# Four-layer transformer kernel on Trainium2: another order of loads, fills and first steps at the opening of the program

## The chip, the cores and the metric

One core of a Trainium2 chip runs the whole program. The metric is the device time of one execution in microseconds (us). The kernel before was run three times: 3911.30, 3908.62 and 3911.24 us, median 3911.24 us. One more execution was profiled; its own time is given below beside its span.

## The reference, cut to what matters

The input is `x` of 32 sequences x 256 tokens x 128 features, float32. Four layers follow each other, each a sum of an attention block and a feed-forward block on the normalised input:

```python
xn = layernorm(x)
x = x + L0_attn(xn) + L0_ffn(xn)    # 16 heads; L0_ffn: rmsnorm, attention over the heads of a token, gated experts
xn = layernorm(x)
x = x + L1_attn(xn) + L1_ffn(xn)    # rotary, causal; gated unit with int32 weights / 127
xn = layernorm(x)
x = x + L2_attn(xn) + L2_ffn(xn)    # rotary; top-2 of 8 experts and a shared one
xn = layernorm(x)
x = x + L3_attn(xn) + L3_ffn(xn)    # rotary, causal; one of 8 experts for each sequence
```

The first block of layer 0 that the change touches is `layernorm`, and inside `L0_ffn` the two folds of weights, `Wdown @ Wup` (scaled by `gamma1`) and `We` (scaled by `gamma2`).

## The kernel before

A batch is one sequence: 256 tokens as two blocks of 128 partitions. Each layer passes over 32 batches; the layers overlap at their borders. Every engine has a program of its own (`sync_program`, `tensor_program`, `scalar_program`, `vector_program`, `gpsimd_program`), and they meet in semaphores only. The order of the work on each engine is written out by hand: a string of words for each layer (`ORDER` for TensorE, `SYNC_ORDER`, `SCALAR_ORDER`, `VECTOR_ORDER`, `GPSIMD_ORDER`). A word is an action, and each action works on a batch some steps ahead of the step it stands in: `load` 4, `stats`, `rstd` and `norm` 3, `A0` to `A3`, `high`, `rest` 2. `begin` is called once ahead of a layer's words.

A batch of layer 0 goes through these steps. ScalarE issues the load of `x` (L781). VectorE takes mean and variance (`ln_stats`, L967 and L972). GpSimd makes the factors of both norms and the normalised `xn` (`rstd` L1292 to L1306, `norm` L1314). TensorE transposes it (`A0`, L521), and ScalarE copies the result to `xnT` (L791). Then come queries and keys (`A1`), the token's own q, k and v (`A3`) and the values (`A2`). Queries and keys are split in three bfloat16 parts (ScalarE L802 and L809, VectorE L1005, GpSimd L1333), and 18 small transfers on SyncE's queue place them in the rows of the stacks `QS` and `KS` (L420, L421), on which the score matmuls run. GpSimd also multiplies q by k for the attention over heads (`products0`, `products1`, L1346), which VectorE sums (L1096).

Ahead of all this stands the opening, which the change rewrites. Before the change it is as follows.

- SyncE issues five loads in this order: the weights of layer 0 as one transfer (L407), those of layer 1 as two (L404, L405), the float32 constants (L412) and the constants that become bfloat16 (L413, into a part of `g`). ScalarE's own queue issues the first batch of `x` (L781), and the second once the first has landed.
- GpSimd clears `V`, then fills each `KS` with 1.0 and each `QS` with 0.0 as bfloat16, one after the other, and writes the ones into `V` (L1271 to L1280).
- VectorE waits for both constants, casts the second to bfloat16 (L939), and then runs `prepare`: it scales `qkv2`, `gate` and `experts` (L949 to L951), waits for TensorE's product of `down` and `up`, and scales that (L953, L954). Only then come the statistics of batch 0.
- TensorE waits for both constants, for all of GpSimd's fills and for the cast before its first matmul; then it waits for the weights:

```python
pe.wait_ge(consts_loaded, 2 * DMA)
pe.wait_ge(cleared, 2 * STACKS + 3)
pe.wait_ge(constb_ready, 1)
```

- GpSimd's `begin` of layer 0 waits for `prepared`, that is, for the last operation of `prepare` (L954), ahead of `rstd` of batch 0.

`DMA` is 16, what one transfer adds to its semaphore, and `STACKS` is 3.

Of the kernel before, what the change touches and what calls it, by code (L numbers as in the profile page):

```python
# [48 lines left out]
LAG = 0.25  # L49
FIRST_CHUNK, CHUNKS = 2, 8  # L50
# [9 lines left out]
def columns(fields):  # L60
# [57 lines left out]
    "O0 M0 F1 rest A3 M1 M2 F3 mix0 gate M3 finish M4 mix1 M5 scores0 stats M6 scores1 softmax_in M7 T0 "  # L118
# [99 lines left out]
def build(nc, x_in_dram, weights_dram, ints_dram, const_dram, constb_dram, out_dram, layers=LAYERS):  # L218
    with ExitStack() as ctx:
# [82 lines left out]
        B.staged = B.g[:, 0:3, :].rearrange("p a t -> p (a t)")[:, 0:CONSTB_N]  # L302

        consts_loaded = sem("consts_loaded")
        cleared = sem("cleared")
        constb_ready = sem("constb_ready")
# [7 lines left out]
        for l in range(layers):  # L314
# [36 lines left out]
            if l == 0:  # L351
                L.sv_ready, L.r_ready = sem(q + "sv_ready"), sem(q + "r_ready")
# [30 lines left out]
        sync_program(nc, block, B, layer_state, read, dram, const, w_sb, xres, consts_loaded, w_loaded)  # L383
        tensor_program(nc, block, B, layer_state, ring, ring_at, tile_full, tile_read, pOZ, pY, c, ident, identb, cb, consts_loaded, cleared, constb_ready, w_loaded, read)
        scalar_program(nc, block, B, layer_state, full, read, dram, xres, pOZ)
        vector_program(nc, block, B, layer_state, full, read, c, w_loaded, consts_loaded, constb, constb_ready)
# [10 lines left out]
def sync_program(nc, block, B, layer_state, read, dram, const, w_sb, xres, consts_loaded, w_loaded):  # L397
# [91 lines left out]
def tensor_program(nc, block, B, layer_state, ring, ring_at, tile_full, tile_read, pOZ, pY, c, ident, identb, cb, consts_loaded, cleared, constb_ready, w_loaded, read):  # L489
    @block.tensor  # L490
    def _(pe):
        pe.wait_ge(consts_loaded, 2 * DMA)
        pe.wait_ge(cleared, 2 * STACKS + 3)
        pe.wait_ge(constb_ready, 1)

        def layer(L):
# [125 lines left out]
            def stage_f0(n, p, s, k):  # L622
# [99 lines left out]
            def begin():  # L722
                if l == 0:
# [26 lines left out]
class Chain:  # L750
# [7 lines left out]
    def __call__(self, instruction, constants=None):  # L758
# [3 lines left out]
        if constants is not None:  # L762
            self.engine.wait_ge(constants, 2 * DMA)
# [3 lines left out]
def scalar_program(nc, block, B, layer_state, full, read, dram, xres, pOZ):  # L767
    @block.scalar
    def _(act):
        def layer(L):  # L770
            l = L.l

            def load(m, p, s):
# [134 lines left out]
            def choice_exp(m, p, s):  # L908
# [5 lines left out]
                "oz": (0, lambda m, p, s: sums_out(m)), "on": (-1, lambda m, p, s: normalised(m)),  # L914
# [20 lines left out]
def vector_program(nc, block, B, layer_state, full, read, c, w_loaded, consts_loaded, constb, constb_ready):  # L935
# [623 lines left out]
```

## Time and profile before

| | |
|---|---|
| three runs | 3908.62 to 3911.30 us, median 3911.24 us |
| the profiled execution, its own time | 3908.83 us |
| its span | 3907.0 us |
| TensorE matmuls busy | 3417.6 us, 87% |
| VectorE busy | 2729.6 us, 70% |
| ScalarE busy | 1939.7 us, 50% |
| GpSimd busy | 1391.1 us, 36% |

The span is what the profile covers, 1.8 us less than the execution's own time. Shares of busy time are means over four layers with different limits, and say little of the first forty microseconds, which are 1% of the span. Those are read from the timeline: the instructions in order of time, each with its start, its duration, and how long its engine had been idle before it and what ended that. PE is TensorE (PEld its weight loads), DVE VectorE, ACT ScalarE, POOL GpSimd, SP SyncE; a q behind the name marks the engine's sequencer issuing a transfer.

### The profile page before, as it was taken

How to read it: one execution, taken by the hardware profiler on the slowest of the kernel's cores; microseconds unless marked ns; L12 is line 12 of the kernel's file. 1: busy time of each engine (PE TensorE's matmuls, PEld its weight loads, DVE VectorE, ACT ScalarE, POOL GpSimd, SP SyncE). 2: the span in 40 equal slices, each digit the busy share in tenths (PEclk: the TensorE clock that was granted, in tenths of full speed). 3: DMA queues.
4: the chain of work that ended last, by engine and by line, in shares of the span. 5: the costliest groups of instructions: out<-in, count | busy, mean ns of one | idle time of the engine just before them, and what ended most of it. 6: DMA issues, size and time to landing. Idle time of an engine off the chain costs nothing. (4 is left out here: it accounts for less than half of the span.)

```text
span 3907.0 us, 76939 instructions
## 1 busy us (share of the span) xinstructions
PE 3417.6 (87%) x28932; PEld 2516.9 (64%) x28932; DVE 2729.6 (70%) x5417; ACT 1939.7 (50%) x3201; POOL 1391.1 (36%) x1677
## 2 busy tenths in 40 slices
PE   3788878787879999999899999999999998999998
PEld 1555555455556777776677777777777776777776
DVE  5777777777766666666667667667666666777775
ACT  1555545555445555555444444444444444666665
POOL 8878878888751121211110010110110012222221
PEclk8999999999889999999999999999999999999999
DMA  2111111111112332222111111111111112222221
GB/s 83 41 38 44 46 46 45 39 41 44 46 34 71 90 83 70 66 72 63 46 41 47 42 49 37 34 39 35 34 41 33 33 32 58 74 73 73 74 75 47
DMA packets 369985, 202.99 MB, mean 52 GB/s; under 512 B 26960, under 2 KB 367056, under 8 KB 369488
## 3 DMA queue, kind: packets, MB, share of 16 engines
q1 hardware_dynamic: 347088, 181.29, 16.9%
q10 hardware_dynamic: 22528, 16.79, 1.5%
q8 instruction: 231, 3.78, 0.4%
q14 instruction: 138, 1.13, 0.1%
HBM read 28.10 MB, written 16.78 MB: 11 GB/s over the span
## 5 line engine op out<-in xcount | busy, mean ns | idle before, releaser
L1084 DVE TENSOR_REDUCE nm<-ring 128x4 f32<-128x1024 f32 (+1 forms) x896 | 1089.2, 1219 | 337.5 <-PE ring L507 322.1
L828 ACT ACTIVATE prob<-ring 128x1024 f32<-128x1024 f32 x896 | 909.1, 1031 | 682.6 <-PE ring L507 672.3
L507 PE MATMUL ring<-QS,KS 128*128 128x256 bf16 (+1 forms) x4096 | 591.0, 260 | 74.3 <-DVE acc L1135 29.8
L507 PE MATMUL ring<-KS,QS 126*128 126x256 bf16 x4096 | 608.2, 264 | 51.3 <-DVE nm L1084 20.8
L507 PE MATMUL ring<-xnT,w_even 128*128 128x256 f32 x2176 | 522.9, 387 | 32.4 <-DVE nm L1084 19.2
L507 PE MATMUL ring<-constb_sb 128*128 128x256 bf16 x2048 | 479.1, 275 | 27.1 <-DVE nm L1084 13.4
L507 PEld LDWEIGHTS ring<-QS,KS 128*128 128x128 bf16 x4096 | 354.1, 98 | 223.4 <-issue 73.8
L507 PEld LDWEIGHTS ring<-KS,QS 126*128 126x128 bf16 x4096 | 365.4, 100 | 196.3 <-issue 53.6
L507 PE MATMUL pOZ<-prob,V 128*32 128x256 f32 (+1 forms) x8192 | 482.2, 358 | 2.6 <-ACT prob L828 2.6
L507 PEld LDWEIGHTS ring<-xnT,w_even 128*128 128x128 f32 x2176 | 399.8, 192 | 106.6 <-DVE nm L1084 28.1
L1333 POOL TENSOR_TENSOR parts<-res,parts 128x512 bf16<-128x512 f32 x128 | 148.4, 1159 | 642.7 <-ACT parts L809 642.7
L879 ACT ACTIVATE sg<-ring 128x512 f32<-128x512 f32 x320 | 176.8, 552 | 329.0 <-PE ring L507 328.6
L1322 POOL TENSOR_TENSOR xb<-x,w_even 128x256 f32<-128x256 f32 x64 | 46.3, 724 | 808.1 <-DVE xo L1221 771.9
L1183 DVE TENSOR_TENSOR g<-ring,sg 128x512 f32<-128x512 f32 (+1 forms) x256 | 168.0, 656 | 231.0 <-ACT sg L879 231.0
L507 PEld LDWEIGHTS pOZ<-prob,V 128*32 128x32 f32 x8192 | 210.3, 109 | 161.2 <-issue 77.8
L1292 POOL TENSOR_SCALAR ve<-mv 128x2 f32<-128x2 f32 x128 | 29.2, 228 | 723.6 <-issue 719.4
L507 PEld LDWEIGHTS ring<-constb_sb 128*128 128x128 bf16 x2048 | 178.3, 97 | 148.7 <-DVE nm L1084 55.3
L507 PEld LDWEIGHTS ring<-w_even,g 128*128 128x128 f32 x2048 | 236.2, 194 | 21.3 <-issue 13.2
L507 PE MATMUL ring<-w_even,g 128*128 128x128 f32 x2048 | 248.4, 280 | 0.0
L507 PE MATMUL ring<-w_even,sg 128*128 128x512 f32 (+2 forms) x512 | 171.6, 455 | 82.0 <-DVE nm L1084 41.3
L507 PE MATMUL ring<-xnT,w_odd 128*128 128x256 f32 (+1 forms) x832 | 208.9, 382 | 1.3 <-ACT xnT L791 1.3
L1314 POOL TENSOR_SCALAR xn<-x,mv,rstd 128x128 f32<-128x128 f32 x256 | 202.3, 798 | 15.9 <-issue 15.9
(176 smaller groups left out, 5253.3 us busy)
## 6 DMA issues: line engine op xcount, KB each, us to landing
QS<-parts SPq DMA_DIRECT2D x1152, 64.0 KB
KS<-parts SPq DMA_DIRECT2D x1152, 64.0 KB
xres<-xo SPq DMA_DIRECT2D x96, 128.0 KB, 1.9
x<-xres ACTq DMA_DIRECT2D x96, 128.0 KB, 2.0
x<-x_dram ACTq DMA_DIRECT2D x32, 128.0 KB, 2.1
QS<-nmT SPq DMA_DIRECT2D x256, 8.0 KB, 1.8
out_dram<-xo SPq DMA_DIRECT2D x32, 128.0 KB, 2.0
w_even<-w_dram SPq DMA_DIRECT2D x4, 505.0 KB, 3.7
```

The lines of the kernel that those rows point to most:

```text
L507: return pe.matmul(out, lhsT, rhs, start=start, stop=stop, skip_group_check=loose)
L828: act.activation(B.prob[:, k % PROBS, :], tile[:, :], ACT.Exp, scale=SCALE).then_inc(done, 1)
L879: act.activation(B.sg[:, k % 2, 0:width], tile[:, 0:width], ACT.Silu).then_inc(L.gated, 1)
L1084: dve.tensor_reduce(B.nm[:, b, h0:h0 + heads], tile[:, :].rearrange("p (h k) -> p h k", k=keys), AX.X, ALU.max, negate=True).then_inc(done, 1)
L1183: dve.tensor_tensor(g, tile[:, BANK:BANK + width], B.sg[:, k % 2, 0:width], ALU.mult).then_inc(done, 1)
L1292: pool.tensor_scalar(B.ve[:, :], B.mv[:, :, 1], 1e-5, None, ALU.add).then_inc(L.ln_var, 1)
L1314: t = pool.tensor_scalar(B.xn[:, p, b * D:(b + 1) * D], B.x[:, s, b * D:(b + 1) * D], B.mv[:, b, 0:1], B.rstd[:, b:b + 1], ALU.subtract, A ...
L1322: t = pool.tensor_tensor(B.xb[:, s, :], B.x[:, s, :], w("bo"), ALU.add)
L1333: pool.tensor_tensor(B.parts[:, q, :, 2, :], B.res[:, :, :], B.parts[:, q, :, 1, :], ALU.subtract)\
```

## The change

- **Loads.** SyncE issues the float32 constants first, then the weights of layer 0 in two transfers, all but `experts` and then `experts`, then the second constants (into `wsel` and not `g`), then the weights of layer 1.
- **Fills.** `KS` is filled by VectorE and `QS` by GpSimd, each as float32 words over the same bytes, half as many elements; GpSimd clears `V` and writes its ones first. `ONE_ONE` is the float32 whose bits are two bfloat16 ones.
- **Order.** VectorE takes the statistics of batch 0 ahead of `prepare`, which moves to a word `late` behind `stats`. ScalarE gets a word `late` too, behind `load`: it scales `experts` by `g2` and casts the second constants.
- **Waits.** TensorE's first matmul waits for the float32 constants and the first part of the weights alone. The fills are awaited by SyncE ahead of its first stack transfer; the cast by TensorE at layer 1; the scaled experts by TensorE at `F4`. GpSimd waits for `prepared` at `base` of batch 0 and no longer ahead of `rstd`.

The diff, cut to its core:

```diff
+ONE_ONE = 1.0 + 0x3F80 / 2.0 ** 23
 SCALAR_ORDER = [
-    "A0 F0 high load on E0 middle ...",
+    "A0 F0 high load late on E0 middle ...",
 VECTOR_ORDER = [
-    "O0 M0 F1 rest ... scores0 stats M6 ...",
+    "O0 M0 F1 rest ... scores0 stats late M6 ...",
...
 sync_program
-                sp.dma_start(w_sb[0][:, 0:WEIGHTS[0][1]], dram.w[0]).then_inc(w_loaded[0], DMA)
-
+                a, b = WEIGHTS[0][0]["experts"]
+                sp.dma_start(w_sb[0][:, 0:a], dram.w[0][:, 0:a]).then_inc(w_loaded[0], DMA)
+                sp.dma_start(w_sb[0][:, a:b], dram.w[0][:, a:b]).then_inc(layer_state[0].experts_loaded, DMA)
+
+        sp.dma_start(const[:, :], dram.const).then_inc(consts_loaded, DMA)
         load_weights(0)
+        sp.dma_start(B.staged, dram.constb).then_inc(constb_loaded, DMA)
         if len(layer_state) > 1:
             load_weights(1)
-        sp.dma_start(const[:, :], dram.const).then_inc(consts_loaded, DMA)
-        sp.dma_start(B.staged, dram.constb).then_inc(consts_loaded, DMA)
...
             def stack(m, p, t):
 
+                if l == 0 and m == 0:
+                    sp.wait_ge(cleared, STACKS + 3)
+                    sp.wait_ge(ks_cleared, STACKS)
...
 tensor_program
-        pe.wait_ge(consts_loaded, 2 * DMA)
-        pe.wait_ge(cleared, 2 * STACKS + 3)
-        pe.wait_ge(constb_ready, 1)
+        pe.wait_ge(consts_loaded, DMA)
...
+                if k == 4 and n == 0:
+                    pe.wait_ge(L.experts_scaled, 1)
...
+                if l == 1:
+                    pe.wait_ge(constb_ready, 1)
...
 scalar_program
+            def late(m, p, s):
+
+                if m == 0:
+                    act.wait_ge(w_loaded[0], DMA)
+                    act.wait_ge(L.experts_loaded, DMA)
+                    act.activation(L.w("experts"), L.w("experts"), ACT.Copy, scale=L.w("g2")).then_inc(L.experts_scaled, 1)
+                    act.wait_ge(constb_loaded, DMA)
+                    act.activation(constb[:, :], B.staged, ACT.Copy).then_inc(constb_ready, 1)
+                    act.wait_ge(cleared, 3)
...
 vector_program
-        dve.wait_ge(consts_loaded, 2 * DMA)
-        dve.tensor_copy(constb[:, :], B.staged).then_inc(constb_ready, 1)
+        for i in range(STACKS):
+            dve.memset(B.KS[i][:, :, :].rearrange("p h t -> p (h t)").bitcast(F32), ONE_ONE).then_inc(ks_cleared, 1)
...
-                    dve.tensor_scalar(w("experts"), w("experts"), g2, None, ALU.mult)
...
-            return by_word(l, prepare, actions)
+            return by_word(l, prepare if l > 0 else lambda: None, actions)
...
 gpsimd_program
-        for i in range(STACKS):
-            pool.wait_ge(cleared, 2 * i + 1)
-            pool.memset(B.KS[i][:, :, :], 1.0).then_inc(cleared, 1)
-            pool.wait_ge(cleared, 2 * i + 2)
-            pool.memset(B.QS[i][:, :, :], 0.0).then_inc(cleared, 1)
-        pool.wait_ge(cleared, 2 * STACKS + 1)
+        pool.wait_ge(cleared, 1)
         for s in range(2):
...
             pool.memset(ones, 1.0).then_inc(cleared, 1)
-        pool.wait_ge(cleared, 2 * STACKS + 3)
-        pool.wait_ge(consts_loaded, 2 * DMA)
+        for i in range(STACKS):
+            pool.memset(B.QS[i][:, :, :].rearrange("p h t -> p (h t)").bitcast(F32), 0.0).then_inc(cleared, 1)
+        pool.wait_ge(consts_loaded, DMA)
...
             def base(m, p, s):
 
                 pool.wait_ge(L.xn_ready, m + 1)
+                if m == 0:
+                    pool.wait_ge(L.prepared, 2 if l == 0 else 1)
...
-            return by_word(l, lambda: pool.wait_ge(L.prepared, 2 if l == 0 else 1), actions)
+            return by_word(l, lambda: None, actions)
```

The order in which the instructions now stand, at three places. A row is an instruction with its line, what it writes and reads, its shape, and the semaphores it waits for.

VectorE, from the start of the program to the split of batch 0's queries and keys (`res`), before:

```order
L939 CAST constb_sb<-g 128x640 [waits consts_loaded]
L949 TENSOR_SCALAR w_even<-w_even 128x128 [waits w_loaded0]
L950 TENSOR_SCALAR w_even<-w_even 128x8
L951 TENSOR_SCALAR w_even<-w_even 128x1024
L953 TENSOR_SCALAR w_even<-ring,w_even 128x256 [waits L0_prepared]
L954 TENSOR_TENSOR w_even<-ring,w_even 128x256
L967 BN_STATS stats<-x 128x6 [waits L0_x_loaded]
L967 BN_STATS stats<-x 128x6
L972 BN_AGGR mv<-stats 128x2 [waits L0_ln_stats,consts_loaded]
L972 BN_AGGR mv<-stats 128x2
L1005 TENSOR_TENSOR res<-ring,parts 128x512 [waits L0_hi_ready,tile_full1]
```

and now:

```order
L960 MEMSET KS 128x2048 x3
L987 BN_STATS stats<-x 128x6 [waits L0_x_loaded]
L987 BN_STATS stats<-x 128x6
L992 BN_AGGR mv<-stats 128x2 [waits L0_ln_stats,consts_loaded]
L992 BN_AGGR mv<-stats 128x2
L970 TENSOR_SCALAR w_even<-w_even 128x128 [waits w_loaded0]
L971 TENSOR_SCALAR w_even<-w_even 128x8
L973 TENSOR_SCALAR w_even<-ring,w_even 128x256 [waits L0_prepared]
L974 TENSOR_TENSOR w_even<-ring,w_even 128x256
L1025 TENSOR_TENSOR res<-ring,parts 128x512 [waits L0_hi_ready,tile_full1]
```

The statistics have moved ahead of the four scalings, the cast and the scaling of `experts` (128x1024) are gone from this engine, and three fills stand first.

GpSimd, from the start to the normalised batch 0, before:

```order
L1271 MEMSET V 128x2048
L1274 MEMSET KS 128x4096 [waits cleared]
L1276 MEMSET QS 128x4096 [waits cleared]
L1274 MEMSET KS 128x4096 [waits cleared]
L1276 MEMSET QS 128x4096 [waits cleared]
L1274 MEMSET KS 128x4096 [waits cleared]
L1276 MEMSET QS 128x4096 [waits cleared]
L1280 MEMSET V 128x32 [waits cleared]
L1280 MEMSET V 128x32
L1292 ISA
L1292 TENSOR_SCALAR ve<-mv 128x2 [waits consts_loaded,L0_prepared,L0_ln_stats,cleared]
L1295 TENSOR_TENSOR rstd<-ve,const_sb 128x2 [waits L0_ln_var]
```

and now:

```order
L1291 MEMSET V 128x2048
L1295 MEMSET V 128x32 [waits cleared]
L1295 MEMSET V 128x32
L1297 MEMSET QS 128x2048 x3
L1308 ISA
L1308 TENSOR_SCALAR ve<-mv 128x2 [waits L0_ln_stats,consts_loaded]
L1311 TENSOR_TENSOR rstd<-ve,const_sb 128x2 [waits L0_ln_var]
```

Six fills of 4096 elements have become three of 2048, and the first operation on the statistics no longer waits for `prepared`.

SyncE's queue, from the start to the first stack transfer, before:

```order
L407 DMA w_even<-w_dram 128x3986
L404 DMA w_odd<-w_dram 128x1796
L405 DMA w_odd<-ints_dram 128x1152
L412 DMA const_sb<-const_dram 128x268
L413 DMA g<-constb_dram 128x640
L420 DMA QS<-parts 8x16x256 [waits L0_hi_ready]
```

and now:

```order
L415 DMA const_sb<-const_dram 128x268
L412 DMA w_even<-w_dram 128x2962
L413 DMA w_even<-w_dram 128x1024
L417 DMA wsel<-constb_dram 128x640
L408 DMA w_odd<-w_dram 128x1796
L409 DMA w_odd<-ints_dram 128x1152
L426 DMA QS<-parts 8x16x256 [waits L0_hi_ready,ks_cleared,cleared]
```

There are six loads in place of five, with the small one first and layer 1's last, and the first stack transfer waits for the fills as well.

## Rows read from the trace of the kernel before

**Rows 1.** The page: the span, and busy tenths of GpSimd in 40 slices.
```profile
span 3907.0 us, 76939 instructions
...
POOL 8878878888751121211110010110110012222221
```

**Rows 2.** Timeline, 0 to 36 us: start, duration, engine, line, operation [idle before <-releaser].
```profile
0.72 1.80 POOL L1271 MEMSET V<- 128x2048 f32 x1 [0.29 <-POOLq L1555]
0.72 0.39 SPq L407 DMA_DIRECT2D w_even<-w_dram  x1
0.73 11.61 ACTq L781 DMA_DIRECT2D x<-x_dram  x2
1.18 0.41 SPq L404 DMA_DIRECT2D w_odd<-w_dram  x1
...
2.58 3.52 POOL L1274 MEMSET KS<- 128x4096 bf16 x1
...
12.37 1.28 ACT L791 ACT_TABLE_LOAD   x1 [12.37 <-DMA x<-x_dram]
...
14.42 2.73 DVE L939 CAST constb_sb<-g 128x640 bf16<-128x640 f32 x1 [14.42 <-DMA g<-constb_dram]
16.86 3.74 POOL L1274 MEMSET KS<- 128x4096 bf16 x1
17.07 3.61 DVE L949 TENSOR_SCALAR w_even<-w_even 128x128 f32<-128x128 f32 x1
...
20.60 0.63 DVE L951 TENSOR_SCALAR w_even<-w_even 128x1024 f32<-128x1024 f32 x1
...
25.05 2.04 PE L507 MATMUL ring<-w_even 128*128 128x256 f32 x4 [25.05 <-POOL V L1280]
...
27.53 0.41 DVE L954 TENSOR_TENSOR w_even<-ring,w_even 128x256 f32<-128x256 f32 x1
27.86 0.48 DVE L967 BATCH_NORM_STATS2 stats<-x 128x6 f32<-128x128 f32 x2
28.44 0.25 DVE L972 BATCH_NORM_AGGREGATE mv<-stats 128x2 f32<-128x6 f32 x2
28.90 0.23 POOL L1292 TENSOR_SCALAR ve<-mv 128x2 f32<-128x2 f32 x1 [3.95 <-DVE mv L972]
...
31.68 1.58 POOL L1314 TENSOR_SCALAR xn<-x,mv,rstd 128x128 f32<-128x128 f32 x2
...
33.41 0.66 PE L521 MATMUL ring<-const_sb,xn 128*128 128x128 f32 x2 [6.32 <-POOL xn L1314]
34.10 0.38 ACT L791 ACTIVATE xnT<-ring 128x256 f32<-128x256 f32 x1 [20.45 <-PE ring L521]
```

**Rows 3.** Transfers issued in 0 to 14 us: queue, size, us from issue to landing.
```profile
w_even<-w_dram SPq DMA_DIRECT2D x1, 1993.0 KB, 8.6
w_odd<-w_dram SPq DMA_DIRECT2D x1, 898.0 KB, 10.3
```

**Rows 4.** The same in 0 to 3 us, with the first load of x alone.
```profile
x<-x_dram ACTq DMA_DIRECT2D x1, 128.0 KB, 11.2
```

**Rows 5.** DMA queues in 3 to 6 us (q1 SyncE's, q10 ScalarE's): packets, MB, share.
```profile
q1 hardware_dynamic: 74, 1.18, 93.6%
q10 hardware_dynamic: 61, 0.03, 3.5%
```

**Rows 6.** Windows, 4 to 10 us: busy of each engine, granted clock, DMA share, GB/s.
```profile
4.00:10.00 6.00, 0.00 (x0) 0.00 (x0) 0.00 (x0) 0.00 (x0) 5.88 (x3) 1.00 0.98 407
```

**Rows 7.** Groups by line, 0 to 60 us: count, busy us, mean ns, idle before.
```profile
L1096 DVE TENSOR_REDUCE qk<-g 128x256 f32<-128x2048 f32 x1 | 2.3, 2285 | 5.4 <-POOL g L1346 5.4
```

**Rows 8.** The same over the whole span, shapes apart.
```profile
L828 ACT ACTIVATE prob<-ring 128x1024 f32<-128x1024 f32 x896 | 909.1, 1031 | 682.6 <-PE ring L507 672.3 <-DMA x<-x_dram 1.4
```

**Rows 9.** Timeline of TensorE from 43 us: the transposes of batch 1.
```profile
54.13 0.69 PE L521 MATMUL ring<-const_sb,xn 128*128 128x128 f32 x2 [15.45 <-POOL xn L1314]
```

**Rows 10.** Windows, 1880 to 1920 us, columns as in rows 6.
```profile
1880.00:1920.00 40.00, 29.87 (x218) 22.09 (x216) 23.73 (x60) 12.86 (x19) 6.87 (x10) 0.83 0.24 68
```

More of the change, by code:

```diff
@@ L117 @@
 VECTOR_ORDER = [
-    "O0 M0 F1 rest A3 M1 M2 F3 mix0 gate M3 finish M4 mix1 M5 scores0 stats M6 scores1 softmax_in M7 T0 "
+    "O0 M0 F1 rest A3 M1 M2 F3 mix0 gate M3 finish M4 mix1 M5 scores0 stats late M6 scores1 softmax_in M7 T0 "
     "softmax_out",
@@ L382, in build @@
         dram.const, dram.constb = const_dram, constb_dram
[L383 to L386, printed above, removed]
+        sync_program(nc, block, B, layer_state, read, dram, const, w_sb, xres, consts_loaded, constb_loaded, w_loaded, cleared, ks_cleared)
+        tensor_program(nc, block, B, layer_state, ring, ring_at, tile_full, tile_read, pOZ, pY, c, ident, identb, cb, consts_loaded, constb_ready, w_loaded, read)
+        scalar_program(nc, block, B, layer_state, full, read, dram, xres, pOZ, w_loaded, constb, constb_loaded, constb_ready, cleared)
+        vector_program(nc, block, B, layer_state, full, read, c, w_loaded, consts_loaded, ks_cleared)
         gpsimd_program(nc, block, B, layer_state, read, c, consts_loaded, cleared, w_loaded)
@@ L394, in slot_rows, with sync_program @@
     return slice(first, first + 4 * HD, 4)
-def sync_program(nc, block, B, layer_state, read, dram, const, w_sb, xres, consts_loaded, w_loaded):
+def sync_program(nc, block, B, layer_state, read, dram, const, w_sb, xres, consts_loaded, constb_loaded, w_loaded, cleared, ks_cleared):
     @block.sync
@@ L762, in __call__, with scalar_program @@
         if constants is not None:
-            self.engine.wait_ge(constants, 2 * DMA)
+            self.engine.wait_ge(constants, DMA)
         self.engine.wait_ge(self.sem, self.m * self.per + self.i)
-def scalar_program(nc, block, B, layer_state, full, read, dram, xres, pOZ):
+def scalar_program(nc, block, B, layer_state, full, read, dram, xres, pOZ, w_loaded, constb, constb_loaded, constb_ready, cleared):
     @block.scalar
@@ L931, in _, with vector_program @@
         along(SCALAR_ORDER, [layer(L) for L in layer_state])
-def vector_program(nc, block, B, layer_state, full, read, c, w_loaded, consts_loaded, constb, constb_ready):
+def vector_program(nc, block, B, layer_state, full, read, c, w_loaded, consts_loaded, ks_cleared):
     @block.vector
     def _(dve):
-        dve.wait_ge(consts_loaded, 2 * DMA)
-        dve.tensor_copy(constb[:, :], B.staged).then_inc(constb_ready, 1)
+        for i in range(STACKS):
+            dve.memset(B.KS[i][:, :, :].rearrange("p h t -> p (h t)").bitcast(F32), ONE_ONE).then_inc(ks_cleared, 1)
         def layer(L):
@@ L968, in ln_stats @@
                 t.then_inc(L.ln_stats, 1)
-                dve.wait_ge(consts_loaded, 2 * DMA)
+                dve.wait_ge(consts_loaded, DMA)
                 dve.wait_ge(L.ln_stats, 2 * m + 1)
@@ L1239, in layer @@
             actions = {
-                "stats": (3, ln_stats), "A1": (2, rotate), "rest": (2, remainder), "A2": (2, values_in),
+                "stats": (3, ln_stats), "late": (3, lambda m, p, s: prepare() if m == 0 else None), "A1": (2, rotate), "rest": (2, remainder), "A2": (2, values_in),
                 "A3": (2, token_qkv), "T0": (1, max_low), "O0": (-1, lambda m, p, s: normalise(m)),
@@ L1288, in rstd @@
             def rstd(m, q, s):
-                pool.wait_ge(consts_loaded, 2 * DMA)
+                pool.wait_ge(consts_loaded, DMA)
                 pool.wait_ge(L.ln_stats, 2 * m + 2)
@@ L1301, in rstd @@
                     pool.tensor_tensor(B.sv[:, 1, :], B.sv[:, 1, :], B.mv[:, :, 1], ALU.mult).then_inc(L.sv_ready, 1)
-                    pool.wait_ge(consts_loaded, 2 * DMA)
+                    pool.wait_ge(consts_loaded, DMA)
                     pool.wait_ge(L.sv_ready, 3 * m + 2)
@@ L1308, in norm @@
             def norm(m, p, s):
-                pool.wait_ge(consts_loaded, 2 * DMA)
+                pool.wait_ge(consts_loaded, DMA)
                 pool.wait_ge(L.rstd_ready, m + 1)
@@ L1375, in choose @@
             def choose(m, q, s):
-                pool.wait_ge(consts_loaded, 2 * DMA)
+                pool.wait_ge(consts_loaded, DMA)
                 pool.wait_ge(L.choice_ready, m + 1)
```

9 lines of the change are left out of this document (6 added, 3 removed), and 2 rows, old and new, of the table SCALAR_ORDER.

## The prediction, made before the changed kernel was run

> **What bounds the kernel now.** I read the page first, then the timeline of the first 36 us, then the transfers, and last what follows the opening.
>
> The page says how large the question is [rows 1]: the span is 3907.0 us, and GpSimd is busy 7 to 8 tenths of the first ten slices, which is layer 0. A head start at the opening is kept only if nothing in the layers behind it runs to a time of its own.
>
> The timeline shows what holds the opening [rows 2]. TensorE's first matmul starts at 25.05 us, and its releaser is GpSimd's last write into `V`: one fill of 1.80 us and six of 3.5 to 4.0 us fill the time to there. All inputs had landed long before, the last of them at 14.42 us, where the cast on VectorE was released. Behind the fills stands a serial chain: four matmuls (2.04 us), two scalings on VectorE, statistics at 27.86, GpSimd's `ve` at 28.90, `xn`, the transposes at 33.41, `xnT` at 34.10. TensorE stands idle meanwhile.
>
> The chain goes on behind that. The transposes of batch 1 wait for GpSimd's `xn` again, until 54.13 [rows 9], since GpSimd has the products of batch 0 to make first. So the fill of the pipeline is a chain of computed results, and it moves as a whole with the first transposes. The only work there that could run to a time of its own is the load of the second `x`, which is looked at below. I therefore cost the change by one number: how much earlier than 33.41 us the transposes of batch 0 start.
>
> **The change part by part.**
>
> *Transfers.* With all loads in flight the transfers move 407 GB/s [rows 6], that is 407 KB a us. The weights of layer 0 (1993 KB) landed at 0.72 + 8.6 = 9.3 us, those of layer 1 (898 KB more) at 1.18 + 10.3 = 11.5 us [rows 2, 3], which is the same rate. Now 134 KB of constants and 2962 x 128 x 4 bytes = 1481 KB of weights stand in front, 378 KB less: 0.9 us earlier, and 0.4 us later for one more issue ahead of it (0.39 us each in rows 2). That gives 8.8 us. The experts (512 KB) follow 1.3 us behind, at 10.1, and the second constants (320 KB) at 10.9.
>
> *The load of x.* This is the term that decides, and no row shows it in the new order. Before, it landed at 0.73 + 11.2 = 11.9 us [rows 2, 4], though it is only 128 KB. The reason is in the packets: in 3 to 6 us SyncE's queue moved 74 of 16 KB, which is one partition's row of weights, and ScalarE's 61 of 0.5 KB [rows 5]. They take turns nearly one for one, and `x` has 256 pieces against 128 rows in each of SyncE's transfers. So `x` has to sit through about two transfers' rows whatever their size. It had missed the first rows, passed the rest of layer 0's weights and all of layer 1's, and landed 0.4 us behind these. In the new order the same turns are the first weights, the experts and a few rows of the second constants. I take 10.3 us, just behind the experts. The ends are 8.8 (with the first weights) and 11.9 (as before).
>
> *Fills.* GpSimd: `V` in 1.80 us, and three of 2048 float32 elements, the size of `V`, in 1.80 us each. They end at 0.72 + 7.4 = 8.1 us. VectorE's fill of 2048 elements is in no row. The nearest are a reduction that reads 2048 elements, 2.29 us [rows 7], and the scaling of 1024 elements, 0.63 us [rows 2], so 1.3 for 2048. I take the slower, being one element at a time: 0.72 + 3 x 2.29 = 7.6 us. Both engines are free before `x` is there, so the fills cost nothing. Without this cover each us by which they end behind 10.3 would count in full. They are awaited by SyncE's queue, whose first stack transfer came behind 37 us before and now comes near 20.
>
> *Statistics first.* From the first statistics to the transposes the chain took 33.41 - 27.86 = 5.55 us [rows 2], and nothing in it changes. `rstd` no longer waits for the scaled weights. With `x` at 10.3 the statistics start at 10.35 and the transposes at **15.9 us**. What VectorE leaves out (cast, experts) was under the fills and counts no more by itself.
>
> *Weights beside it.* The weights land at 8.8, and the four matmuls take 2.04 us: 10.9. VectorE has ended its statistics at 11.2, then scales twice (under 0.63 us each once no fill holds it), and the last two take 0.81 (27.13 to 27.94). That is 13.3 us at the latest, and TensorE wants it at 15.9. Hidden, by 2.6 us.
>
> *ScalarE.* It waits for the experts until 10.1, then a table load of 1.28 [rows 2], a copy of 1024 elements (1.03, as the exponentials of that size [rows 8]), a cast of 640 (0.65, estimated from the same row), and the issue of the second `x` (about 0.4). It is free near 13.6. Behind it stands the copy to `xnT`, due at 16.6. Hidden, by 3 us. The second `x` then lands near 16 or, at a load's worst 11.2 us, at 25. It is wanted near 47 - 17.5 = 29.5.
>
> *The waits* at `F4`, at `base` and at layer 1 stand for things made before 14 us and cost nothing.
>
> **Sum.** 33.41 - 15.9 = **17.5 us** earlier. The profiled execution took 3908.83 us, so it would take 3891.3. The median of the runs stands 2.4 us above the profiled one; from there it is **3893.7 us**, which I give. About 0.2% (7.8 us) is what a measurement of this kernel can tell from no change.
>
> **Rivals.**
>
> *VectorE's fills are held by GpSimd's* (chance 0.10). Rows 2 show such a hold. The cast took 2.73 us and ended just as GpSimd began its next fill at 16.86; the scaling of 128 elements then took 3.61 us and ended with that fill, where 1024 elements behind it took 0.63. Against it stands that both held operations read memory, and a fill does not. If VectorE's fills wait, they follow at 8.1 and end between 8.1 + 3 x 1.3 = 12.0 and 8.1 + 6.9 = 15.0 us. The statistics then start 1.7 to 4.7 us later than forecast: 3895.4 to 3898.4 us. The Trainium skill (SBUF — State Buffer, Who interferes with whom) says that a VectorE operation outside the two-port modes with at most one input from SBUF does not contend with GpSimd; by it this rival falls, and no row here has such a fill.
>
> *x stays as late as before* (0.05). Were the delay one of the whole burst and not of turns, it would land at 11.9: 1.6 us lost, 3895.3 us.
>
> *x gets through early* (0.08). If a turn let several pieces of 512 bytes pass, `x` would land with or ahead of the first weights. The statistics would start behind GpSimd's fills at 8.1, the transposes at 13.7, and the weights path (10.9 + 0.6 + 0.6 + 0.8 = 12.9) would be just met: 19.7 us gained, 3891.5 us. Rows 5 speak against it, with 61 pieces beside 74 rows. The Trainium skill (DMA: Bandwidth & Descriptors, Queues, rings and completion order) says that an engine drains a whole packet, typically 9 to 17 descriptors, before it switches queues. By that `x` would need one or two turns and come early also before the change, which rows 4 do not show.
>
> *The lead is given back* (0.04). If something behind the opening waited for a time and not for a result, the same slack would open there. A load or a clock could do that. The loads of layer 1's weights stand last but end by some 14.5 us, as all 4 MB did before. I find no such wait, and it would read 3904 to 3911 us.
>
> *Slower, by the clock* (0.03). Behind layer 0, where TensorE is the bound, the granted clock dips at the borders of layers. One such stretch reads 0.83 over 40 us [rows 10], that is 13.6 us at 1.2 GHz in place of 2.4, worth up to 6.8 us. The change shifts all that TensorE does in time, and I cannot exclude that the dips fall otherwise. One more stretch costs up to 6.8 us and leaves a gain of 10.7. The sign turns with the third, and slower by 0.2% takes four: 3893.7 + 27.2 = 3920.9 us. The first part of a run is too little of a cause for that, so I leave it a small chance.
>
> **How the numbers follow.** The forecast has 0.70. The range starts below the early case, 3891.5 less the 2.4 us by which runs differ: 3889. It ends above the late end of the held fills: 3898.4 and 1.4, near 3900. That leaves out the last two rivals. Faster by over 0.2% is 0.70 + 0.10 + 0.05 + 0.08 = 0.93, within 0.2% 0.04, slower 0.03.
>
> **What would show it.** The timeline of the changed kernel should have three fills of about 2.2 us on VectorE and three of 1.8 us on GpSimd beside each other, none much longer. The first matmul should start at 8.9 with the weights as its releaser, and the statistics near 10.3 with the load of `x`. The transposes of batch 0 should start near 15.9, and those of batch 1 near 54.1 - 17.5 = 36.6. ScalarE's `late` should end before 16. Fills of over 3 us on VectorE would make the first rival right; statistics near 8 or near 12 the load's rivals. If the transposes of batch 1 moved by 17.5 and the end by less than 10, the sum would be right and the lead lost behind it, and the windows by layer would say where.

## The result, and the profile after

The changed kernel takes 3884.56 us (median of 6 runs, 3882.99 to 3893.87). The kernel before, run beside it, takes 3908.51 us (median of 6, 3905.75 to 3911.30). The ratio is 0.9942, 95% interval 0.9929 to 0.9955. The change gains 23.9 us where 17.5 were forecast, and ends below the range's low end of 3889. The profiled execution took 3884.82 us over a span of 3883.0.

The timeline of the opening, in the columns of rows 2:

```profile
0.72 1.80 POOL L1291 MEMSET V<- 128x2048 f32 x1 [0.29 <-POOLq L1573]
...
1.22 1.76 DVE L960 MEMSET KS<- 128x2048 f32 x1 [1.22 <-PEq L1573]
...
2.70 5.29 POOL L1297 MEMSET QS<- 128x2048 f32 x3
...
5.50 1.76 DVE L960 MEMSET KS<- 128x2048 f32 x1 [0.38 <-issue]
7.18 0.42 DVE L987 BATCH_NORM_STATS2 stats<-x 128x6 f32<-128x128 f32 x2
...
7.79 2.04 PE L514 MATMUL ring<-w_even 128*128 128x256 f32 x4 [7.79 <-DMA w_even<-w_dram]
...
9.03 1.28 ACT L802 ACT_TABLE_LOAD   x1 [9.03 <-DMA w_even<-w_dram]
...
10.27 0.41 DVE L974 TENSOR_TENSOR w_even<-ring,w_even 128x256 f32<-128x256 f32 x1
10.33 1.15 ACT L802 ACTIVATE w_even<-w_even 128x1024 f32<-128x1024 f32 x1
10.96 1.59 POOL L1330 TENSOR_SCALAR xn<-x,mv,rstd 128x128 f32<-128x128 f32 x2
11.38 0.72 ACT L804 ACTIVATE constb_sb<-wsel 128x640 bf16<-128x640 f32 x1
...
12.69 0.66 PE L528 MATMUL ring<-const_sb,xn 128*128 128x128 f32 x2 [2.86 <-POOL xn L1330]
13.39 0.38 ACT L812 ACTIVATE xnT<-ring 128x256 f32<-128x256 f32 x1 [1.29 <-PE ring L528]
```

This answers to rows 2. The fills now stand beside each other and end at 7.26 us (VectorE) and 7.99 us (GpSimd), where GpSimd's alone ran to 25. The statistics start at 7.18 us, behind VectorE's last fill and not behind the load of `x`. TensorE's weight matmuls start with their weights at 7.8, and the scalings behind them end at 10.7, before `xn` is there at 12.55. The transposes of batch 0 start at 12.69 us, 20.72 us before the 33.41 of rows 2; a start at 15.9 was forecast. From the first statistics to the transposes it is 5.51 us (5.55 forecast), so the whole difference of 3.2 us lies in when the statistics start. ScalarE's `late` (9.0 to 12.1) ends 1.3 us ahead of the copy to `xnT`.

The transfers in 1 to 3 us, queues (q1 SyncE's, q10 ScalarE's; packets, MB, share) and then issues with us to landing:

```profile
q1 hardware_dynamic: 150, 0.21, 54.2%
q10 hardware_dynamic: 197, 0.10, 16.2%
...
w_even<-w_dram SPq DMA_DIRECT2D x1, 1481.0 KB, 6.5
...
const_sb<-const_dram SPq DMA_DIRECT2D x1, 134.0 KB, 2.6
x<-x_dram ACTq DMA_DIRECT2D x1, 128.0 KB, 2.9
```

The queues in 2.4 to 2.8 us, and then in 2.8 to 3.4 us:

```profile
q1 hardware_dynamic: 85, 0.08, 59.2%
q10 hardware_dynamic: 88, 0.05, 37.1%
...
q1 hardware_dynamic: 27, 0.20, 103.1%
q10 hardware_dynamic: 184, 0.09, 48.8%
```

Here is the term that was missed. `x` landed 2.9 us after its issue, at 3.6 us, where rows 4 had 11.2. Between 1 and 3 us SyncE's queue moved 150 packets with 0.21 MB, most of them the constants' rows of 1 KB, and ScalarE's 197, nearly all of 0.5 KB. The finer windows show two stretches. Up to 2.8 us `x` takes turns with SyncE's packets nearly one for one, 88 beside 85. From 2.8 to 3.4 us the other 184 pass beside 27, nearly seven to one, and those 27 with their 0.20 MB include the first weight rows of 12 KB.

TensorE's timeline at batch 1:

```profile
33.42 0.69 PE L528 MATMUL ring<-const_sb,xn 128*128 128x128 f32 x2 [15.37 <-POOL xn L1330]
```

In rows 9 it stood at 54.13: the fill of the pipeline has moved by 20.71 us, as a whole. The span fell by 24.0, so 3.3 us of the gain in this pair of profiles come from behind it. The table below puts 3.0 of them in batches 1 to 25.

### The profile page after: what moved, and what is told of

It is laid out like the page before. It is cut to its first block and busy times, and to the rows that moved or that the text cites. A ratio compares the mean times of both kernels' runs of the same rounds, so it can differ in the third digit from the quotient of the medians.

```text
span 3883.0 us, 76944 instructions
## 1 busy us (share of the span) xinstructions
PE 3414.1 (88%) x28932; PEld 2514.4 (65%) x28932; DVE 2727.5 (70%) x5418; ACT 1942.8 (50%) x3203; POOL 1376.0 (35%) x1674
## 5 line engine op out<-in xcount | busy, mean ns | idle before, releaser
L514 PE MATMUL ring<-KS,QS 126*128 126x256 bf16 x4096 | 607.7, 264 | 51.3 <-DVE nm L1104 20.7
```

The costliest lines, as they stand in the source:

```text
L514: return pe.matmul(out, lhsT, rhs, start=start, stop=stop, skip_group_check=loose)
```

## Experiments

Each kernel has one profile and at least five timed executions beside the kernel before; the changed kernel has two such sets. Since the openings turned out exact and the ends did not, this table cuts every profile at the same places. They are starts of instructions in its timeline: the transposes' first weight load, and the last sum of batches 0, 25 and 31 of layer 0 (L1221 of the kernel before, L1241 of the changed one). In brackets stands how many of the batches 1 to 25 took over 35 us. The kernels are those of the sections below.

```
kernel            transposes  to end of  batches   batches    from there   span
                  of batch 0  batch 0    1 to 25   26 to 31   to the end
before               33.37      98.0     866.4 (4)   202.9      2706.3    3907.0
b_loads              33.40      99.7     867.4 (5)   206.1      2706.7    3913.3
b_fills              23.37      98.0     860.7 (2)   205.6      2706.2    3893.9
a_stats_behind       16.37      98.1     863.4 (3)   202.3      2706.1    3886.3
a_fills_one          17.83      98.7     860.7 (2)   202.2      2706.4    3885.9
a_consts_behind      14.72     101.6     860.8 (2)   202.2      2706.4    3885.7
changed kernel       12.66      98.0     863.4 (3)   202.7      2706.2    3883.0
a_again              12.66     100.7     863.5 (3)   206.3      2706.4    3889.6
a_early               9.51     103.9     866.1 (4)   206.0      2706.6    3892.1
b_busy               33.38      99.1     853.6 (1)   204.2      2708.3    3898.6
a_busy               12.65      98.2     853.2 (1)   204.4      2708.2    3876.6
a_best               10.26      99.9     854.5 (2)   202.0      2706.2    3872.9
a_late_last          10.46     100.8     853.2 (1)   202.3      2706.4    3873.2
```

The first column is set by each kernel's opening. The fifth, 2.7 ms of work, repeats to 0.6 us but for `b_busy` and `a_busy` (2 us more; `a_best` and `a_late_last`, with the same added matmuls, do not have it, and it stays open). The rest of what scatters lies in layer 0.

### The load of x: constants behind the weights

```diff
-        sp.dma_start(const[:, :], dram.const).then_inc(consts_loaded, DMA)
         load_weights(0)
+        sp.dma_start(const[:, :], dram.const).then_inc(consts_loaded, DMA)
```

> The changed kernel with the float32 constants loaded behind the weights of layer 0. Theory (turns): x came at 4.1 us since only constants' rows of 1 KB stood beside it while its 16 turns passed; with rows of 12 KB first it misses the first, takes turns with the rest and with the experts' rows, and lands at 9 to 10.5 us, as was forecast for the change itself. The transposes of batch 0 start at 14.5 to 16.0 us in place of 12.7, the span grows by 2 to 3 us. Rival (x is early because it is issued beside a small transfer of any kind, or since the burst is shorter): it still lands near 4 us and the statistics' second half waits for the constants, until 8 to 9 us.

The load of `x` in 0 to 3 us, the queues in 3 to 6 us, and the timeline:

```profile
x<-x_dram ACTq DMA_DIRECT2D x1, 128.0 KB, 8.4
```

```profile
q1 hardware_dynamic: 96, 1.14, 90.8%
q10 hardware_dynamic: 88, 0.05, 5.7%
```

```profile
9.19 0.49 DVE L987 BATCH_NORM_STATS2 stats<-x 128x6 f32<-128x128 f32 x2 [1.92 <-DMA x<-x_dram]
...
14.75 0.66 PE L528 MATMUL ring<-const_sb,xn 128*128 128x128 f32 x2 [3.29 <-POOL xn L1330]
```

`x` now lands at 0.73 + 8.4 = 9.1 us, the statistics wait for it until 9.19, and the transposes start at 14.75, 2.1 us later. The forecast's picture of turns fits this order: in 3 to 6 us 88 pieces of `x` passed beside 96 rows of 12 KB, and `x` landed within the 9 to 10.5 us expected. So the place of the constants decides when `x` lands. The turns alone do not explain why it is as early as 3.6 us with the constants in front, since its last 184 packets did not pass one by one. The median was 3892.84 us, ratio 0.9956 (0.9943 to 0.9970). That is 8.3 us above the changed kernel's 3884.56 and 5.2 above the 3887.66 of its second set, more than the 2.1 us of the opening; its single runs lie 10.7 us apart, and the rest has no cause shown.

### The kernel before with the loads alone

```diff
+        sp.dma_start(const[:, :], dram.const).then_inc(consts_loaded, DMA)
         load_weights(0)
+        sp.dma_start(B.staged, dram.constb).then_inc(consts_loaded, DMA)
         if len(layer_state) > 1:
             load_weights(1)
-        sp.dma_start(const[:, :], dram.const).then_inc(consts_loaded, DMA)
-        sp.dma_start(B.staged, dram.constb).then_inc(consts_loaded, DMA)
```

> The kernel before with the loads alone in the new order (float32 constants, weights of layer 0 as one transfer, second constants, weights of layer 1). All theories: GpSimd's fills still end near 25 us, so the first matmul stays at 25.0 and the transposes of batch 0 near 33.4; the cast starts earlier, near 11. No change of the span beyond one long batch (2.6 us). Turns: x lands at 4 us here too.

`x` landed 2.9 us after its issue here too (11.2 in rows 4), with only the loads changed, and the cast started at 10.37 in place of 14.42. The two stretches are there as well: 86 of its packets beside 82 in 2.4 to 2.8 us, then 170 beside 17 in 2.8 to 3.4. The transposes stayed at 33.43. Ratio 1.0002 (0.9993 to 1.0012): no difference. Its span is 6.3 us longer than before's with the same opening, though, and the table shows where: 1.7 in the first batch, 1.0 in the next 25, 3.2 in the last six. That was more than the one long batch expected, and the first sign that the 3.3 us above need no cause in the change.

### The kernel before with the fills alone

```diff
+        for i in range(STACKS):
+            dve.memset(B.KS[i]...bitcast(F32), ONE_ONE).then_inc(ks_cleared, 1)
         dve.wait_ge(consts_loaded, 2 * DMA)
...
-            pool.memset(B.KS[i][:, :, :], 1.0).then_inc(cleared, 1)
-            pool.memset(B.QS[i][:, :, :], 0.0).then_inc(cleared, 1)
+            pool.memset(B.QS[i]...bitcast(F32), 0.0).then_inc(cleared, 1)
```

> The kernel before with the fills alone as in the change (GpSimd and VectorE, float32), still awaited by TensorE; loads and order as before. Theory: the fills end near 8 us and no longer bound; the last load does, at 14.4 us, with the cast (0.35 us once nothing holds it) and TensorE's matmuls behind it. Statistics near 17.8, transposes of batch 0 near 23.4, that is 10.0 us of the 20.7; the other 10.7 come from loads, order and waits together, though the loads alone gave nothing. Rival (the fills are the whole of it): 18 us or more.

The timeline:

```profile
14.29 0.49 DVE L944 CAST constb_sb<-g 128x640 bf16<-128x640 f32 x1 [7.02 <-DMA g<-constb_dram]
...
17.85 0.48 DVE L972 BATCH_NORM_STATS2 stats<-x 128x6 f32<-128x128 f32 x2
...
23.41 0.66 PE L524 MATMUL ring<-const_sb,xn 128*128 128x128 f32 x2 [6.32 <-POOL xn L1316]
```

The cast starts when its load lands, at 14.29 us, takes 0.49 in place of the 2.73 of rows 2, and the chain behind it is the old one: transposes at 23.41, 10.0 us of the 20.7. The loads alone gave nothing and the fills alone half. That the rest needs the loads, the order and the waits together is an argument and not shown: no run takes two of the three, and none takes the waits alone. Median 3896.92 us, ratio 0.9973 (0.9963 to 0.9984); the medians differ by 10.2 us.

### The changed kernel with statistics behind the weights

```diff
-    "... scores0 stats late M6 ..."
+    "... scores0 late stats M6 ..."
```

> The changed kernel with the statistics of batch 0 behind the scaled weights again on VectorE. Theory: they start once the last scaling ends, at 10.7 us in place of 7.2, and the transposes of batch 0 follow 5.5 us behind, at 16.2 in place of 12.7: 3.5 us lost in the opening. Span 3.5 us longer within one long batch (2.6 us).

```profile
10.51 0.41 DVE L974 TENSOR_TENSOR w_even<-ring,w_even 128x256 f32<-128x256 f32 x1
...
10.84 0.48 DVE L987 BATCH_NORM_STATS2 stats<-x 128x6 f32<-128x128 f32 x2
...
16.40 0.66 PE L528 MATMUL ring<-const_sb,xn 128*128 128x128 f32 x2 [6.32 <-POOL xn L1330]
```

The statistics start as the last scaling ends, at 10.84, and the transposes at 16.40: 3.7 us lost in the opening, and a span 3.3 longer. Median 3888.09 us, ratio 0.9953 (0.9940 to 0.9967).

### The changed kernel with all fills on GpSimd

```diff
-        for i in range(STACKS):
-            dve.memset(B.KS[i]...bitcast(F32), ONE_ONE).then_inc(ks_cleared, 1)
...
             pool.memset(B.QS[i]...bitcast(F32), 0.0).then_inc(cleared, 1)
+            pool.memset(B.KS[i]...bitcast(F32), ONE_ONE).then_inc(ks_cleared, 1)
```

> The changed kernel with all six float32 fills on GpSimd. Theory: they end at 2.8 + 6 x 1.77 = 13.4 us, and GpSimd's first step on the statistics starts there and not at 8.2; transposes at 17.8 to 17.9 in place of 12.7: 5.2 us lost. VectorE takes the statistics as soon as x is there, near 4.2 us, which shows directly when x came. Rival (the fills' split costs nothing since GpSimd alone would be in time): no loss.

```profile
3.67 0.49 DVE L985 BATCH_NORM_STATS2 stats<-x 128x6 f32<-128x128 f32 x2 [3.67 <-DMA x<-x_dram]
...
7.65 2.15 DVE L968 TENSOR_SCALAR w_even<-w_even 128x128 f32<-128x128 f32 x1 [3.14 <-DMA w_even<-w_dram]
...
7.85 1.96 DVE L969 TENSOR_SCALAR w_even<-w_even 128x8 f32<-128x8 f32 x1
...
9.66 1.90 POOL L1295 MEMSET QS<- 128x2048 f32 x1
...
13.36 0.23 POOL L1307 TENSOR_SCALAR ve<-mv 128x2 f32<-128x2 f32 x1
...
17.86 0.66 PE L528 MATMUL ring<-const_sb,xn 128*128 128x128 f32 x2 [8.06 <-POOL xn L1329]
```

With VectorE free, its statistics start at 3.67 us, as soon as `x` is there. GpSimd's fills end at 13.3 and its `ve` starts at 13.36: transposes at 17.86, 5.2 us lost. The span is only 2.9 us longer, as this profile has one long batch fewer. The rows also settle the forecast's first rival. VectorE's scalings beside GpSimd's fills took 2.15 and 1.96 us (0.26 and 0.23 in the changed kernel, as GpSimd's ended), so the hold of rows 2 is there. Yet in the changed kernel VectorE's fills took 1.76 us each with GpSimd's beside them and were not held. By the Trainium skill (SBUF — State Buffer, Who interferes with whom) only VectorE operations of certain modes or with two inputs contend; the rows agree for a fill, which has none. Median 3891.55 us, ratio 0.9965 (0.9951 to 0.9979).

### The changed kernel once more

> The changed kernel once more, unchanged, to see what its own runs differ by. Theory (clock): the opening repeats to 0.1 us (transposes of batch 0 near 12.7), and what differs between two profiles is which batches of layer 0 are long (36.8 us in place of 34.2) and how long the fill of the pipeline takes to the end of batch 0 (98.0 to 101.5 us); the span moves by these. Its median against the kernel before falls between 18 and 25 us. Rival (the extra 3.3 us belong to the change): it stands again at 23.5 to 24.5 us.

The edit is none. The transposes of batch 0 start at 12.69 us again, and the span is 3889.6, 6.6 us longer. By the table, 2.7 us arise before the end of batch 0, 0.1 in the next 25 batches and 3.6 in the last six. The way in which `x` passes is less regular: 123 of its packets beside 63 in 2.4 to 2.8 us, then 131 beside 17 to 3.4. The median was 3887.66 us, and in that set of runs the kernels stood 19.5 us apart by medians and 20.7 by means (22.7 by means in the first set). So a difference of 3.3 us beyond the opening is within what layer 0 scatters by. In the first pair of profiles 3.0 us of it are one long batch fewer (3 for 4 in the table).

### What makes batches long: TensorE kept busy in its pause

The windows of two neighbouring batches of the changed kernel, 455.7 to 489.9 us and 489.9 to 526.7 (columns: stretch, length, busy us of PE, PEld, DVE, ACT, POOL, granted clock, DMA share, GB/s):

```profile
455.70:489.90 34.20, 27.30 (x206) 17.73 (x206) 27.10 (x39) 17.85 (x42) 28.30 (x33) 0.95 0.16 43
489.90:526.70 36.80, 29.87 (x206) 19.35 (x206) 27.25 (x39) 17.93 (x42) 29.47 (x34) 0.86 0.16 44
```

They do the same 206 matmuls, one in 34.20 us and one in 36.80. VectorE and ScalarE are busy alike; TensorE is busy 2.6 us more, at a clock of 0.86 and not 0.95. The projections of the shorter batch and of the longer one, in TensorE's timeline:

```profile
475.96 1.03 PE L514 MATMUL ring<-xnT,w_even 128*128 128x256 f32 x4
476.82 1.45 PE L514 MATMUL ring<-w_even,xnT 128*128 128x384 f32 x4
```

```profile
510.63 1.91 PE L514 MATMUL ring<-xnT,w_even 128*128 128x256 f32 x4
512.34 2.76 PE L514 MATMUL ring<-w_even,xnT 128*128 128x384 f32 x4
```

The same matmuls take 1.03 + 1.45 us in one and 1.91 + 2.76 in the other. Ahead of them TensorE pauses in every batch for the maxima, 67.4 us in all over the 23 batches between 200 and 1000 us (the value behind the last bar; the other columns are those of rows 7):

```profile
L570 PE MATMUL ring<-const_sb,nm 128*16 128x128 f32 x46 | 13.4, 395 | 67.4 <-issue 67.4
```

The row gives "issue" as the releaser; that the pause is for the maxima is read from the order of the work, and the same row of `a_busy` below names them. The clock falls within that pause and comes back while TensorE is busy again. Windows of the changed kernel, the first two of the shorter batch, the third of the longer:

```profile
472.00:474.00 2.00, 2.00 (x11) 1.65 (x10) 1.48 (x4) 1.03 (x3) 0.00 (x0) 0.50 0.00 0
476.00:478.00 2.00, 2.00 (x10) 1.43 (x9) 1.78 (x7) 0.60 (x1) 2.00 (x2) 1.00 0.00 0
510.00:512.00 2.00, 2.00 (x8) 1.73 (x8) 1.68 (x6) 0.00 (x0) 2.00 (x3) 0.50 0.00 0
```

0.50 is 1.2 GHz. In the shorter batch the clock is back before the projections, in the longer one it stays low over them. By the two windows above, 0.95 over 34.2 us is 3.4 us at half the clock, and 0.86 over 36.8 us is 10.3. So I filled the pause, in the kernel before (`b_busy`) and in the changed one (`a_busy`):

```diff
             def stage_t(m, q, s, k):
+                if l == 0:
+                    tile, filled = take(m, "T", 0)
+                    for i in range(16):
+                        mm(tile[:, 0:S], B.QS[s][0:KM, 0, 0:P], B.KS[s][0:KM, 0, 0:S])
                 for slot, i in last.items():
...
+                if l > 0:
-                tile, filled = take(m, "T", 0)
+                    tile, filled = take(m, "T", 0)
```

> The kernel before, with 16 matmuls of no use (128x256, bf16, into the tile that the transposes of the maxima then overwrite) ahead of TensorE's wait for the maxima in each batch of layer 0. Theory (clock): in layer 0 TensorE pauses some 4 us there in each batch, the granted clock falls to 1.2 GHz behind the pause for 3.4 us (10.2 us in some batches), and a long fall costs its batch 2.6 us. With the pause filled, layer 0 shows no low clock from batch 1 on, no batch of 36.8 us, and the span falls by 4 to 5 x 2.6 = 10 to 13 us, more if the short falls cost too. Rival (the fall is not what makes these batches long): the clock changes and the long batches stay, the span falls by under 3 us, or rises by the matmuls if they stand in the way.

> The changed kernel with the same 16 matmuls. Theory (the part of the gain beyond the opening's 20.7 us is one long fall of the clock fewer in layer 0): with no long batch in either, the spans of this and of the kernel before with the same matmuls differ by 20.7 us, within 0.5. Rival (something else in the change gives 3.3 us): they differ by 24 us. It should be the fastest of the four.

The same group of instructions in `a_busy`, and one of its batches in the windows:

```profile
L575 PE MATMUL ring<-const_sb,nm 128*16 128x128 f32 x46 | 8.7, 270 | 28.3 <-DVE nm L1109 28.3
```

```profile
453.20:487.30 34.10, 27.96 (x222) 18.28 (x222) 27.17 (x39) 17.74 (x42) 28.34 (x33) 1.00 0.16 43
```

The pause is down from 67.4 to 28.3 us over 23 batches, the clock reads 1.00, and the batch takes 34.10 us. Batches 1 to 25 fell from 863.4 to 853.2 us (866.4 to 853.6 in the kernel before), and only one of them is over 35 us, at 35.6. That the clock makes the long batches has two supports: the same projections take 2.2 us more at the lower clock, of the 2.6, and with matmuls of no use in the pause the clock stayed up and the long batches went. The edit also takes the tile `T` ahead of the reads of the maxima's tiles; that part was not tried without the matmuls. Why the clock comes back late in some batches stays open. Medians: 3897.72 us, ratio 0.9967 (0.9955 to 0.9979), and 3874.76 us, ratio 0.9911 (0.9897 to 0.9924).

The test of the remainder missed its mark. The pair should have differed by 20.7 us within 0.5; the spans differ by 22.0 and the medians by 23.0. By the table 20.7 of it is the opening and 0.9 the fill to the end of batch 0. The added matmuls stand in batch 0 too (in `b_busy` they start at 76.50 us and take 3.60), and it scatters all the same. The single runs of `b_busy` still lie 7 us apart (3893.20 to 3900.36), which stays open.

### The last holds of the opening

`a_early`: fills two and three behind the statistics and the norm, another tile for the weight product, and TensorE's wait for `prepared` at `A3` of batch 0 and no longer ahead of the transposes. The diff shows `KS`; `QS` is split in the same way behind `xn` on GpSimd. `a_best` has the 16 matmuls as well.

```diff
-        for i in range(STACKS):
+        for i in range(1):
             dve.memset(B.KS[i]...
...
+                if l == 0 and m == 0:
+                    for i in range(1, STACKS):
+                        dve.memset(B.KS[i]...
...
-                    mm(ring[0][:, 0:2 * D], w("down"), w("up"))
+                    mm(ring[2][:, 0:2 * D], w("down"), w("up"))
...
-                pe.wait_ge(L.prepared, 2 if l == 0 else 1)
+                if l == 0 and m == 0 and k == 3:
+                    pe.wait_ge(L.prepared, 2)
```

> The changed kernel with the last holds of the opening moved: only the first of three fills on each engine stands ahead of the statistics and of the norm, the others behind, and TensorE's product of the weights goes to the third tile of the ring, so that the transposes do not wait for its reading. Theory: statistics at 4.2, xn at 9.6, the transposes follow TensorE's weight matmuls at 9.8: 2.9 us earlier than 12.7, the stacks are filled by 13.2, ahead of the first stack transfer. Median 2.9 us under the changed kernel, within 2.6. Rival: a fill left behind holds a later step (the first stack transfer, or VectorE's scalings held by GpSimd's fills), and nothing is gained.

> Both together: the earlier opening and the 16 matmuls in TensorE's pause in layer 0. Theory: the two gains stand on different ground and add up: 2.9 us and 9.8 us under the changed kernel, about 3872 us, and some 37 us under the kernel before. Rival: they overlap and it is no faster than with the matmuls alone (3874.8 us).

The timeline of `a_early`:

```profile
7.35 2.03 POOL L1336 TENSOR_SCALAR xn<-x,mv,rstd 128x128 f32<-128x128 f32 x2
...
9.93 0.63 PE L530 MATMUL ring<-const_sb,xn 128*128 128x128 f32 x2
...
11.68 0.72 ACT L807 ACTIVATE constb_sb<-wsel 128x640 bf16<-128x640 f32 x1
12.31 0.36 ACT L815 ACTIVATE xnT<-ring 128x256 f32<-128x256 f32 x1
```

`xn` is ready at 9.4. The transposes' first weight load starts at 9.51, 3.1 us earlier by the table, and their first matmul at 9.93, behind TensorE's weight matmuls, 2.8 us earlier. But `xnT` waits on ScalarE behind the cast until 12.31, and the query and key matmuls start at 12.72 in place of 13.82: only 1.1 us are left. That was not among the expectations: the price of ScalarE's `late` had been hidden by the very chain that became shorter. Medians 3886.80 us (ratio 0.9944, 0.9931 to 0.9958) beside 3887.66 of the changed kernel, not to be told apart, and 3875.34 us (0.9918, 0.9904 to 0.9931) beside the 3874.76 of `a_busy`. Whether the two gains add up can't be read from this: the opening's part was 1.1 us (1.7 in `a_best`, whose query and key matmuls start at 12.15), less than the runs differ by. The 2.9 us of the expectation were not there to add.

The last version is `a_best` with ScalarE's `late` moved behind `A2`; its wait for the cleared `V` moves to `A2` of batch 0.

```diff
-    "A0 F0 high load late on E0 ... E7 oz A2 tokens T0"
+    "A0 F0 high load on E0 ... E7 oz A2 late tokens T0"
```

> The version with both, and ScalarE's scaling of the experts and cast (late) moved behind the values of batch 0. Theory: the earlier opening gave only 1.1 us at the query and key matmuls of batch 0 and not 2.9, since xnT waited on ScalarE behind the table load, the experts and the cast until 12.3 us. With these behind, xnT is written 0.7 us after the transposes, near 11.0, the query and key matmuls start at 11.4 in place of 12.15, and the transposes of batch 1 at 31.5 in place of 32.3. The median moves by 0.7 us, which the runs can't tell from 3875.3. Rival: the fills left behind on GpSimd (until 13.7) now hold the first stack transfer or the norm, and nothing moves in the profile either.

```profile
7.58 2.83 POOL L1342 TENSOR_SCALAR xn<-x,mv,rstd 128x128 f32<-128x128 f32 x2
...
11.19 0.38 ACT L819 ACTIVATE xnT<-ring 128x256 f32<-128x256 f32 x1 [5.74 <-PE ring L530]
```

```profile
31.78 0.69 PE L530 MATMUL ring<-const_sb,xn 128*128 128x128 f32 x2 [14.70 <-POOL xn L1342]
```

`xnT` is written at 11.19, behind the transposes, and the transposes of batch 1 start at 31.78 in place of the 32.29 of `a_best`: the hold was `late`, though of the 0.8 us forecast 0.5 came. The median, 3875.94 us (ratio 0.9923, 0.9910 to 0.9937), cannot show it. `a_busy`, `a_best` and this version are the fastest, 32 to 35 us under the kernel before by medians, and not to be told from each other.

## Why the prediction was wrong

- **What bounds the opening.** Right. With the opening rebuilt, batch 1 moved by 20.71 us where batch 0 moved by 20.72.
- **The load of x.** This step failed: "In the new order the same turns are the first weights, the experts and a few rows of the second constants." It left the constants' own rows out of the turns, though they now stand first, and carried over that `x` misses the first rows. `x` landed at 3.6 us and not at 10.3. The place of the constants is shown as the cause: behind the weights they gave 9.1, and the loads alone in the kernel before gave 3.6 as well. One for one held in both orders with wide rows in front and for the first third of `x` in this profile of the new order (88 beside 85 packets). The other two thirds passed seven to one (184 beside 27). So the picture of turns failed there too, and the rival "x gets through early", whose condition was several pieces in a turn, may be right in more than its outcome (19.7 us forecast, 20.7 measured). Whether a turn let several pieces pass, or SyncE's queue had for a moment no row ready, no run separates.
- **Statistics.** With `x` early they waited for the fills, which the forecast had called free with that cover. The early rival started them behind GpSimd's fills, at 8.1. They started behind VectorE's, at 7.18, beside GpSimd's last, and that is nearly all of its missing 1.0 us.
- **Fills.** GpSimd's ended at 7.99 (8.1 forecast), VectorE's took 1.76 us each and began 2.14 us apart (2.29 taken, 1.3 the other bound), and no hold appeared.
- **Weights.** They landed at 7.7 (8.8 forecast); hidden, by 2.0 us and not 2.6. ScalarE's `late` was hidden by 1.3 us and not by 3. Both held. Why the weights came 1.1 us earlier than by the rate was not followed.
- **The waits** at `F4`, `base` and layer 1 cost nothing that shows: the columns of the table are those of before but for one long batch.
- **The range.** Its low end took the early rival's 3891.5 and 2.4 us of spread. The early rival's gain was 1.0 us short, and the spread of this kernel is larger, since each long batch is 2.6 us and the first batch and the last ones of layer 0 move by 3 to 4 us each. The first three runs of before lay only 2.7 us apart; the changed kernel's eleven lie 10.9 apart (3882.99 to 3893.87). The baseline moved too, from 3911.24 (three runs) to 3908.51 (six). So of the 9.1 us between the forecast 3893.7 and the measured 3884.56, 2.7 are the baseline's and 3.2 the opening's. The other 3.2 have no cause in the forecast's terms, and the second set of runs does not repeat them (19.5 us apart by medians). That the median fell below 3889 is in part such scatter; that the opening came 3.2 us earlier is not.

## What to carry to other kernels

Order the loads of a burst by what is small and awaited first, and look which rows stand in front beside a small load on another queue: here 134 KB in rows of 1 KB in front let it land 8 us earlier than rows of 16 KB did. Read the packets of both queues in short windows before a rule is made of a mean over microseconds. When an opening gets shorter, list what the old chain had hidden (here ScalarE's `late`), as that is the next bound. Where the clock falls in TensorE's pauses, cut the profiles at fixed places before a few microseconds are put down to a change; and where the pause comes in each step, fill it with matmuls: here that was worth 10 to 12 us by medians.

## What the runs showed of the hardware that was not expected

- In layer 0 the granted clock stood at 1.2 GHz for 3.4 us in the shorter batch looked at, from within TensorE's pause on, and a batch in which it stood there for 10.3 us took 36.8 us in place of 34.2. With the pause filled, all but one or two of the batches 1 to 25 took 34.0 to 34.4.
- VectorE's fill of 2048 float32 elements took 1.76 us beside GpSimd's of 1.80. A scaling of 128 elements beside such a fill took 2.15 us in place of 0.26.
- VectorE began its three fills 2.14 us apart though each took 1.76: 0.38 us between two, which GpSimd's three, 5.29 us together, do not show.
- In 2.8 to 3.4 us the changed kernel's `x` moved 184 packets beside 27 on SyncE's queue, where in 3 to 6 us of the kernel before it had moved 61 beside 74.
- GpSimd's `xn` of batch 0 took 2.03 us in `a_early`, beside VectorE's third fill and the first scalings, 2.83 in `a_late_last`, beside the same, and 1.59 in the changed kernel. Which of these slows it was not tried.
